# A graph-and-mixer network on one core: one message stage instead of a turn and three steps, and scatters drained in fours

### What does this kernel compute?

```
deg = max(segment_sum(1, dst), 1)                # edges into each row
xn  = layernorm(x)
agg = segment_sum(weight * xn[src], dst)         # message sums
y   = agg + eps_weight * xn
h   = relu(batchnorm(y @ w1.T))                  # statistics over all rows
u   = (h @ w2.T) * deg ** -0.5
gnn = relu(batchnorm(u)) + xn                    # statistics over all rows
x   = x + gnn + mixer0(xn)                       # mixer0: 4 layers of linear attention and MLP
x   = x + experts(layernorm(x))                  # experts: adds its input; 8 of them, weighted top 2
xn  = layernorm(x)
x   = x + graph_attention(xn) + mixer1(xn)       # the second block
x   = x + close(layernorm(x))                    # a routed MLP
```

### Which lines change?

- **Scatters in fours.** Each scatter order gets two semaphores, one for the even fours and one for the odd. Ahead of four f POOL waits for four f-2, so two fours may be under way; no wait stands behind a four. `pool_spread_first` waits for all of them at its end. Beside the mixer each four is still waited for (`pool_spread_landed`).
- **One stage for turn and message layer.** `turn_sums` and `batchnorm_factors` are gone. The new `message_layer` reads `acc` in SBUF, in 25 groups of 256 rows: TensorE transposes a group into PSUM, VectorE joins it with `xn` straight out of PSUM, TensorE multiplies by w1, ScalarE copies to `z`, VectorE takes statistics. Meanwhile the degree factors are made, stored, and loaded once over all partitions (`norm_row`). Behind the first factors, the 25 chunks go through Relu, w2, the degree factors and statistics, without a barrier; `u` is stored in DRAM, and the second factors stay in SBUF (`factors`). POOL issues 96 second scatters here.
- **The last step in the experts.** For each chunk SP loads `u`, `x`, and the rows of `xn` and of the mixer. ScalarE does the second Relu (`rectify`), VectorE adds x (`plus_x`, feature-major) and, by rows, xn and the mixer's rows; in `stat0` it adds the rows of both into `x1`, in SBUF. `rectify` and `plus_x` for chunk c+2 stand at expert 0 of chunk c; `turn_x`, `stat0`, `roots`, `rows0`, `turn_t` and `keep_t` move one expert later each. The stage now issues 468 second scatters.

The diff, cut to its core:

```diff
     def pool_spread_first(self, pool):
         for j in range(ET):
-            self.pool_scatter(pool, 0, j, self.scattered)
-            if j % DRAIN == DRAIN - 1:
-                pool.wait_ge(self.scattered, 16 * (j + 1))
+            four = j // FOUR
+            if j % FOUR == 0 and four >= 2:
+                pool.wait_ge(self.scattered[four % 2], 16 * FOUR * (four // 2))
+            self.pool_scatter(pool, 0, j, self.scattered[four % 2])
+        for b in range(2):
+            pool.wait_ge(self.scattered[b], 16 * (ET // 2))
 
     def pool_spread_second(self, pool, j0, j1):
         for j in range(j0, j1):
-            self.pool_scatter(pool, 1, j, self.spread)
-            if j % DRAIN == DRAIN - 1:
-                pool.wait_ge(self.spread, 16 * (j + 1))
+            four = j // FOUR
+            if j % FOUR == 0 and four >= 2:
+                pool.wait_ge(self.spread[four % 2], 16 * FOUR * (four // 2))
+            self.pool_scatter(pool, 1, j, self.spread[four % 2])
+
+    def pool_spread_landed(self, pool, j1):
+        four = (j1 - 1) // FOUR
+        pool.wait_ge(self.spread[four % 2], 16 * FOUR * (four // 2 + 1))
 
     def pool_prepare(self, pool):
...
+        @block.sync
+        def _(sp):
+            def load(g):
+                after(sp, joined, g - 2)
+                sp.dma_start(xn[g % 3][:, :, 0:width[g]], xn_d[:, :, g * GW:g * GW + width[g]]).then_inc(xn_in[g % 3], 16)
+            sp.dma_start(ident[:, :], c_d["ident"]).then_inc(first, 16)
+            load(0)
+            for to, src in const_loads:
+                sp.dma_start(to[:], src).then_inc(consts, 16)
+            for g in range(1, 4):
+                load(g)
+            sp.wait_ge(inverted, 1)
+            sp.dma_start(norm_d.rearrange("(h l) -> h l", l=P), norm[:, :]).then_inc(norm_saved, 16)
+            for g in range(4, 8):
+                load(g)
+            sp.wait_ge(norm_saved, 16)
+            sp.dma_start(norm_row[:, :], norm_d[0:N].partition_broadcast(P)).then_inc(norm_in, 16)
+            for g in range(8, NG):
+                load(g)
+            for c in range(NCH):
+                sp.wait_ge(u_kept, c + 1)
+                sp.dma_start(u_d[:, :, c * CW:(c + 1) * CW], z[:, :, c * CW:(c + 1) * CW]).then_inc(u_saved[c % 2], 16)
+            for b in range(2):
+                sp.wait_ge(u_saved[b], 16 * len(range(b, NCH, 2)))
+
...
+            pe.wait_ge(first, 16)
+            pe.wait_ge(counted, 1)
+            nc.tensor.transpose(d_ps[0:HB, 0:P], deg[:, :], ident[:, :]).then_inc(deg_turned, 1)
+            turn(0)
+            turn(1)
+            pe.wait_ge(consts, 16 * len(const_loads))
+            for g in range(NG):
+                if g + 2 < NG:
+                    turn(g + 2)
+                pe.wait_ge(joined, g + 1)
+                after(pe, z_kept, g - 2)
+                product(w1, m_ps[g % 3], y[g % 3], width[g], z_made)
+            pe.wait_ge(z_kept, NG)
+            for c in range(NCH):
+                pe.wait_ge(curved, c + 1)
+                after(pe, u_kept, c - 2)
+                product(w2, m_ps[c % 3], y[c % 3], CW, u_made)
...
+            act.wait_ge(deg_turned, 1)
+            nc.scalar.activation(root[:, :], d_ps[0:HB, 0:P], ACT.Sqrt).then_inc(rooted, 1)
+            for g in range(NG):
+                act.wait_ge(z_made, g + 1)
+                nc.scalar.activation(z[:, :, g * GW:g * GW + width[g]], m_ps[g % 3][:, :].rearrange("p (h c) -> p h c", h=2)[:, :, 0:width[g]],
+                                     ACT.Copy).then_inc(z_kept, 1)
+            act.wait_ge(eps_set, 1)
+            deviation(0)
+            act.wait_ge(factored[0], 5)
+            act.wait_ge(z_made, NG)
+            act.wait_ge(z_kept, NG)
+            for c in range(NCH):
+                after(act, u_made, c - 2)
+                for h in range(2):
+                    ins = nc.scalar.activation(y[c % 3][:, h, 0:CW], z[:, h, c * CW:(c + 1) * CW], ACT.Relu, bias=shift1[:, h:h + 1], scale=scale1[:, h:h + 1])
+                ins.then_inc(curved, 1)
+            deviation(1)
...
+            def join(g):
+                dve.wait_ge(turned, g + 1)
+                dve.wait_ge(xn_in[g % 3], 16 * (g // 3) + 16)
+                after(dve, z_made, g - 2)
+                nc.vector.scalar_tensor_tensor(y[g % 3][:, :, 0:width[g]], xn[g % 3][:, :, 0:width[g]], epsw[:, 0:1],
+                                               o_ps[g % 3][:, :].rearrange("p (k c) -> p k c", k=2)[:, :, 0:width[g]], ALU.mult, ALU.add).then_inc(joined, 1)
+
+            def statistics(c, statted):
+                for h in range(2):
+                    ins = nc.vector.bn_stats(stats[:, h, c, :], z[:, h, c * CW:(c + 1) * CW])
+                ins.then_inc(statted, 1)
...
+            nc.vector.memset(eps_t[:, :], 1e-5).then_inc(eps_set, 1)
+            nc.vector.tensor_scalar(deg[:, :], acc[:, :, D], 1.0, None, ALU.max).then_inc(counted, 1)
+            dve.wait_ge(consts, 16 * len(const_loads))
+            join(0)
+            dve.wait_ge(rooted, 1)
+            nc.vector.reciprocal(norm[:, :], root[:, :]).then_inc(inverted, 1)
+            for g in range(NG):
+                if g + 1 < NG:
+                    join(g + 1)
+                dve.wait_ge(z_kept, g + 1)
+                statistics(g, statted1)
+            factors_of(0, statted1, gain1, offset1, scale1[:, :], shift1[:, :])
+            dve.wait_ge(norm_in, 16)
+            for c in range(NCH):
+                dve.wait_ge(u_made, c + 1)
+                nc.vector.tensor_tensor(z[:, :, c * CW:(c + 1) * CW], m_ps[c % 3][:, :].rearrange("p (h c) -> p h c", h=2)[:, :, 0:CW],
+                                        norm_row[:, None, c * CW:(c + 1) * CW].to_broadcast([P, 2, CW]), ALU.mult).then_inc(u_kept, 1)
+                dve.wait_ge(u_kept, c + 1)
+                statistics(c, statted2)
+            factors_of(1, statted2, gain2, offset2, scale2, shift2)
+
...
                 after(sp, x_turned, c - 2)
+                after(sp, x1_made, c - 2)
+                sp.dma_start(uin[c % 3][:, :, :], u_d[:, :, c * CW:(c + 1) * CW]).then_inc(x_in[c % 3], 16)
                 sp.dma_start(xin[c % 3][:, :, :], x_d[:, :, c * CW:(c + 1) * CW]).then_inc(x_in[c % 3], 16)
+                sp.dma_start(xnin[c % 3][:, :, :], rows_of(xn_d, c)).then_inc(x_in[c % 3], 16)
+                sp.dma_start(mixin[c % 3][:, :, :], rows_of(mix_d, c)).then_inc(x_in[c % 3], 16)
...
-                    if e == 1 and c + 2 < NCH:
+                    if e == 2 and c + 2 < NCH:
                         turn_x(c + 2)
                     if e in (2, 4) and 0 <= c - 2:
                         project_rows(c - 2, e // 2 - 1)
-                    if e == 5 and c + 2 < NCH:
+                    if e == 6 and c + 2 < NCH:
                         turn_t(c + 2)
                     if e == 6 and c + 1 < NCH:
...
+            def rectify(c):
+                act.wait_ge(x_in[c % 3], 64 * (c // 3) + 64)
+                for h in range(2):
+                    ins = nc.scalar.activation(uin[c % 3][:, h, :], uin[c % 3][:, h, :], ACT.Relu, bias=factors[:, 2 + h:3 + h], scale=factors[:, h:h + 1])
+                ins.then_inc(curved, 1)
...
+                    if e == 0 and c + 2 < NCH:
+                        rectify(c + 2)
+                    if e == 3:
                         act.preload_act_table_set("natural_log_exp_and_others")
                         roots(c + 2 if c + 2 < NCH else None, c + 1 if c + 1 < NCH else None, c - 1 if c >= 1 else None)
-                    if e == 6:
+                    if e == 7:
                         if c + 2 < NCH:
                             keep_t(c + 2)
...
+            def plus_x(c):
+                dve.wait_ge(x_in[c % 3], 64 * (c // 3) + 64)
+                dve.wait_ge(curved, c + 1)
+                nc.vector.tensor_tensor(uin[c % 3][:, :, :], uin[c % 3][:, :, :], xin[c % 3][:, :, :], ALU.add).then_inc(x_added, 1)
+                nc.vector.tensor_tensor(mixin[c % 3][:, :, :], mixin[c % 3][:, :, :], xnin[c % 3][:, :, :], ALU.add).then_inc(rows_added, 1)
+
             def stat0(c):
                 dve.wait_ge(x_turned, c + 1)
+                dve.wait_ge(rows_added, c + 1)
+                after(dve, t_made, c - 1)
+                nc.vector.tensor_tensor(x1[c % 2][:, :, :], rows_ps, mixin[c % 3][:, :, :], ALU.add).then_inc(x1_made, 1)
+                dve.wait_ge(x1_made, c + 1)
                 after(dve, aggred0, c - 1)
                 for j in range(2):
-                    ins = nc.vector.bn_stats(stats0[c % 2][:, j, :], turn_ps[0:TT, j * D:(j + 1) * D])
+                    ins = nc.vector.bn_stats(stats0[c % 2][:, j, :], x1[c % 2][:, j, :])
...
+                    if e == 0 and c + 2 < NCH:
+                        plus_x(c + 2)
                     if e == 0 and 0 <= c - 1 < NCH:
                         stat1(c - 1)
-                    if e == 1 and c + 2 < NCH:
+                    if e == 2 and c + 2 < NCH:
```

(36 more changed lines are left out.)

305 lines of the change are left out of this document (81 added, 224 removed).

### What does the profiler show before the change?

How to read it: one execution, slowest core, us unless ns; L and a number is a source line. 1 busy time by engine, 2 the same in 40 slices (tenths; PEclk the granted TensorE clock), 3 DMA queues, 4 the chain that set the end, 5 groups by cost and what they waited for, 6 DMA issues and landing times. The chain is left out here.

```text
span 6689.5 us, 87639 instructions
## 1 busy us (share of the span) xinstructions
PE 5302.9 (79%) x25860; PEld 4453.1 (67%) x25860; DVE 3514.2 (53%) x8926; ACT 2890.8 (43%) x6920; POOL 3374.8 (50%) x3345
## 2 busy tenths in 40 slices
PE   6047997794388799887998528999967888887699
PEld 4045886683377688776887417888835666666588
DVE  4975666621137533375332434444466777777551
ACT  2223444441246555465554123333335555555344
POOL 0045555556646666466554645661023777777200
PEclk7578999897699899998999858999978999999799
DMA  4012222211234433344334352111032444444611
GB/s 115 25 43 67 48 48 52 71 44 23 66 95 134 116 96 92 93 133 117 92 89 92 94 154 62 34 33 32 27 93 76 110 112 112 111 110 106 90 41 34
DMA packets 423344, 532.32 MB, mean 80 GB/s; under 512 B 100344, under 2 KB 360922, under 8 KB 420570
## 3 DMA queue, kind: packets, MB, share of 16 engines
q1 hardware_dynamic: 287866, 289.80, 15.3%
q0 software_dynamic: 135008, 236.92, 14.9%
HBM read 411.61 MB, written 114.84 MB: 79 GB/s over the span
## 5 line engine op out<-in xcount | busy, mean ns | idle before, releaser
L236 POOL DMA_INDIRECT sorted_dst<-edges_record,edges_place x784 | 791.0, 1009 | 775.2 <-DMA sorted_dst<-edges_record,edges_place 328.6
L1634 POOL DMA_INDIRECT messages_g<-h_rows,messages_idx x880 | 917.2, 1042 | 444.5 <-issue 264.0
L267 POOL DMA_INDIRECT edges_g<-xn_rows,edges_idx x880 | 863.3, 981 | 505.8 <-issue 240.9
L236 POOL DMA_INDIRECT sorted_src<-edges_record,edges_place x784 | 779.0, 994 | 652.8 <-issue 207.4
L990 PE MATMUL forward_f_ps<-forward_out,forward_w 128*128 128x250 f32 x3200 | 737.0, 377 | 197.0 <-ACT forward_out L629 192.4
L990 PEld LDWEIGHTS forward_f_ps<-forward_out,forward_w 128*128 128x128 f32 x3200 | 611.4, 191 | 273.9 <-ACT forward_out L629 192.8
L1000 PE MATMUL forward_y_ps<-forward_w,forward_g 128*125 128x256 f32 x3200 | 722.7, 379 | 0.0
L1000 PEld LDWEIGHTS forward_y_ps<-forward_w,forward_g 128*125 128x125 f32 x3200 | 592.3, 187 | 84.9
L1803 PE MATMUL forward_s_ps<-messages_g,messages_one 128*128 128x257 f32 x1760 | 471.2, 413 | 129.8 <-DVE messages_one L1714 122.5
L1019 ACT ACTIVATE forward_g<-forward_f_ps,forward_b 128x250 f32<-128x250 f32 x800 | 331.8, 466 | 450.0 <-PE forward_f_ps L990 448.8
L1803 PEld LDWEIGHTS forward_s_ps<-messages_g,messages_one 128*128 128x128 f32 x1760 | 338.5, 202 | 209.8 <-DVE messages_one L1714 154.7
(11 more groups left out here) (459 smaller groups left out, 10660.0 us busy)
## 6 DMA issues: line engine op xcount, KB each, us to landing
mix_rows<-forward_y SPq DMA_DIRECT2D x125, 250.0 KB
qT<-attend_qT SPq DMA_DIRECT2D x100, 250.0 KB, 3.1
forward_q<-qT SPq DMA_DIRECT2D x100, 250.0 KB
attend_x<-mix_rows SPq DMA_DIRECT2D x75, 250.0 KB
forward_xin<-mix_rows SPq DMA_DIRECT2D x75, 250.0 KB
edges_g<-xn_rows,edges_idx POOLq DMA_INDIRECT x880, 3.7
messages_g<-h_rows,messages_idx POOLq DMA_INDIRECT x880
sorted_dst<-edges_record,edges_place POOLq DMA_INDIRECT x784
```

The costliest lines, as they stand in the source:

```text
L236: self.nc.gpsimd.indirect_dma_start(self.orders[s][0], bass.IndirectOffsetOnAxis(self.place[s][:, j:j + 1], 0), self.record[s][:, j, :], N ...
L267: self.nc.gpsimd.indirect_dma_start(self.g[n % GR][:, j, 0:D], None, self.table_d, bass.IndirectOffsetOnAxis(self.idx[:, t:t + 1], 0)).the ...
L1634: self.nc.gpsimd.indirect_dma_start(self.g[n % GR][:, j, :], None, self.table_d, bass.IndirectOffsetOnAxis(self.idx[:, t:t + 1], 0)).then_inc(
```

### How long did it take before?

| what | value |
|---|---|
| median of 3 runs | 6689.16 us (6687.9 to 6704.43) |
| profiled execution: its own time; its span | 6691.31 us; 6689.5 us |
| mean granted TensorE clock | 0.903 |
| busy: PE, PEld | 5302.9 us (79%), 4453.1 us (67%) |
| busy: DVE, ACT, POOL | 3514.2 us (53%), 2890.8 us (43%), 3374.8 us (50%) |

### What did the forecast say?

TensorE bounds most windows, except a POOL-only hole before the first edge gather and the turn and message layer. 6689.5 - 192.4 - 245.9 + 7.4 = 6258.6, adjusted to 6258 us; range 6238 to 6303.

### Did it help?

The kernel now needs 6.5% less time.

The changed kernel took 6259.91 us, the median of 4 runs (6249.26 to 6265.08), against 6694.15 us for the kernel before beside it. The ratio is 0.9355, with a 95% interval from 0.9342 to 0.9368. The forecast was 6258 us. The profiled execution took 6262.46 us, with a span of 6260.7 us and a mean granted clock of 0.928.

What follows compares the result with a forecast made beforehand.

Steps and rivals of the forecast that it cites:

- First scatter: POOL's first scatter, in fours: all 328.6 us of drain waits go, ending at 1418 us; gain 192.4 us.
- 134 us of cover: First edge gather ready at about 1442 us, some 134 us before ScalarE asks, so the hole closes.
- POOL's sum: Message stage: 96 issues, gaps, drains and 6.7 us to the next step make 131.5 us; stage worth 245.9 us.
- the chain: Message stage's work on the other engines: 8 + 46 + 8 + 3 + 44 + 5.5 = 115 us, covered by POOL.
- Pass one ... 25 x 1.84 = 46 us: Message stage's first pass: VectorE's join and two statistics for 25 groups, with 18% added, take 46 us.
- The spread of the degrees: Message stage: loading degrees over all partitions takes 13 us; groups in hand cover some 5, costing 8 (0 to 13).
- rival 3: Experts: TensorE waits because the roots come 1.5 us later than thought, 20 us more: 6278 us; chance 0.09.
- 7 x 0.57 = 4.0: Experts' start: seven more loads ahead of the second chunk's landing cost 4.0 us, part of +7.4 us (3 to 12).
- signs: Also: POOL idle below 30 us, no ScalarE stall, message stage about 132 us ended by POOL, experts' TensorE 50.00 of 50.
- Rival 1: First scatter: part of the drains is backlog; the hole keeps up to 57 us: 6258 to 6315 us; chance 0.10.
- rival 4: Scatters: each four waits as long as an eight did, making the kernel slower: 6868 us; chance 0.03.
- Rival 2: Message stage ends after 131.5 us: chain 156 or more (6288), or POOL's issues stretched by VectorE (6271); chance 0.12.

Runs made afterwards that it cites:

- fours_only: Kernel before with only the scatters in fours; turn, three steps and experts as they were: ratio 0.9704 to the kernel before.
- stage_only: Changed kernel with scatters waited for in eights as before; one-stage message layer and longer experts stay: ratio 0.9654 to the kernel before.
- start_order: Changed kernel with the second chunk's rectify and plus_x behind the first chunk's statistics, root and rows at the experts' start: ratio 0.9349 to the kernel before.
- tuned3: Changed kernel with start_order's order, experts' weights loaded in the message stage, norm_row behind the last xn load, 76 scatters there: ratio 0.9305 to the kernel before.
- two probes: Changed kernel plus two VectorE additions per second-pass chunk, inputs both from SBUF or one from PSUM: 6277.4 and 6279.5 us, one run each.

### Why was the prediction right, and where it was not?

**First scatter: right in its effect, its time too short.** The drains were latency, as the earlier trace rows said: 311 of 328.6 us went. But the scatter ended at 1479.3, not 1418. Of these 62 us, 22 are longer issues (813.1 for 791.0), 23 are gaps (255.8 for 232.7), and 17 the waits left over. The gaps didn't get longer, but more: where a drain had stood a gap of 0.30 us stands now, 766 gaps instead of 686, and the sum had put them at nothing. The longer issues lie in the stretch of the ranking: without drains 278 issues fell beside it instead of 210. By the timelines 73 of these (before: 48) overlap the ranking's scan or its predicated copy on VectorE, which read only SBUF, and took 1.70 us in the mean (before: 1.62); the others took 0.96. I carried the old mean over to a queue that is now packed more tightly beside the instructions that slow it. The 134 us of cover that I had reckoned shrank to about 72 (from 1479.3 + 24 to 1575.0, where ScalarE began to scale), which was enough.

The mixer gave 201.8 us where I had said that more than 192.4 can't be won. fours_only gave 195.9. The traces show 198 us at the hole itself: from the first matmul that reads `forward_diag` (L976; L985 in after) in the second layer to the same in the third it was 985.1 us before (1332.1 to 2317.2), 786.9 in after, 786.7 in fours_only and 979.1 in stage_only. The part above 192.4 is at least partly the hole's edge: five matmuls took 2.45 us behind it, where eight take 1.89 in the rows above. What lies outside this stretch is within the spread of the traces and stays open.

**Message stage: POOL's sum right, the chain mis-sized.** POOL's issues ended 125.5 us in (forecast 124.8), and the end behind them took 9.1 us instead of 6.7. The step that failed is the chain, "Pass one ... 25 x 1.84 = 46 us". I had counted VectorE's work. TensorE sets the pace, by the two windows above: pass one has twelve of its instructions to a group, 18.00 x 12/101 = 2.14 us (53 us for 25), and pass two eight to a chunk, 35.00 x 8/168 = 1.67 us (42 us, where I had 44). The spread of the degrees cost what was forecast: it landed 12.8 us after its issue (13), and the join stood 6.3 us (8); not forecast was TensorE's half clock behind it, in the row with 3.78 us (granted clock 0.50 in its window). In the rows, the first join came 6.5 us in (8); from it to the aggregates of pass one 64.7 us went by (46 and the 8); from there to the first product of pass two 7.7 (3, since the sum has the factors alone, and not the first chunk's way through ScalarE and TensorE); pass two took 41.9 (44), and the rest 2.8 (5.5). The chain was 123.5 us, not 115. It stood behind POOL, so it cost nothing, but the margin was 10 us and not 16.

**Experts: the steady state right, the start half its size.** TensorE never waited in the chunks, so rival 3 fell: the stage's +16.0 is all in front of the first matmul. The failed step is "7 x 0.57 = 4.0": it counts the issues of the added loads, and not the time until the 2 MB of the two chunks have landed: the last of these loads was issued 10.5 us into the stage and landed 9 us later. (The sum's terms also add up to 7.3, not 7.4.) The second chunk's landing, 19.5 us in, then stood ahead of the first chunk's statistics, by the order on VectorE. In start_order, where it doesn't, the first statistics came 13.9 us in, and not 22.7.

Of the signs that the prediction had named for being right, two failed: the last scatter to dst was issued at 1479.3 us (1415 to 1450), and the first statistics came 22.7 us into the experts (14). The others came true. The prediction also counts two barriers as gone; it is three, of four, but its sum doesn't use them.

**The rivals.** Rival 1 (backlog) was right by 17.1 us of 328.6, too little to matter; rival 4 fell with it. Rival 2 named the chain at 156 us, too much, and POOL's stretch beside the joins, which did not come: an issue took 0.960 us in that stage, as the group of its scatters shows:

```profile
L237 POOL DMA_INDIRECT sorted_src<-edges_record,edges_place x96 | 92.2, 960 | 88.4 <-POOLq L80 55.8 <-issue 28.6 <-DMA sorted_src<-edges_record,edges_place 4.0
```

There I misapplied the rule. The Trainium skill, SBUF — State Buffer, section Who interferes with whom, says that a VectorE instruction with two SBUF inputs contends with a GpSimd instruction that reads SBUF, and that one with at most one SBUF input, outside VectorE's two-port modes, does not. The joins and products here have one input in PSUM. The two probes agree with these two sentences: 1.21 and 0.96 us. The section also says that `tensor_tensor`, which the probes use, did not stall a DMA, for a reason that it calls inferred; for the issue of an indirect DMA the 1.21 us say otherwise, and the measurement decides.

### What carries over to other kernels?

When waits are taken out of a queue, its remaining instructions move closer together in time: cost them by the rows of the stretch into which they move, not by the old mean. For a fused stage, sum every engine's work for each chunk, TensorE's too, before naming its bound. At a stage's start count the time until the loads of the first result have landed, and not their issues alone, and look at the order in each queue: a second chunk's work that stands ahead of the first's makes its load part of the start.

### What did the runs show of the hardware that was not expected?

- An indirect DMA's issue on POOL takes 0.96 us alone or beside VectorE work with an input in PSUM, and 1.21 us beside an addition of 128x500 with both inputs in SBUF. Beside the ranking's scan and predicated copy (128x784) it took 1.70 us in the mean, and 2.38 in the row shown.
- POOL's drain at the barrier ended 8 us behind the end of its last issue, and the barrier waits for it. Here the last scatters of a stage cost more than their issue.
- A stop of TensorE of 5.9 us was followed by eight matmuls at granted clock 0.50 (3.78 for 1.89 us); the whole loss was some 9 us, as the trace of tuned3 shows by removing it. In start_order a wait of 3.4 us was followed by the same (3.70 us, 0.50).
